# A second place for the packed token rows of an attention and expert kernel

## The edit

`xn`, `xT` and `rope_sb` become parts of one tile, `early`, of the same size. Its first 2080 words are a second place for the packed rows, over `xn`, `xT` and the first 32 words of `rope_sb`. Sequences 0 and 2 use the first place, 1 and 3 the second. `slot_u` has two tables, and the semaphores of the rows become four, one for each place and half. The waits of `row_high`, `set_slots` and `set_gates` now are for the sequence before the last one, so those of sequence 1 go. `xg` moves to behind the second place. The constant column of each place is set by two memsets on GpSimd, each waited for: those of the first place in the prologue, where two stood before without a wait, those of the second in step 2, behind `scale_v` and ahead of sequence 0's first sends.

```diff
@@ -151,9 +151,11 @@
-        xn = sb("xn", [P, NT, E])
-        xT = sb("xT", [P, L])
-        rope_sb = sb("rope_sb", [P, 4, 512])
+        early = sb("early", [P, NT * E + L + 4 * 512])
+        xn = early[:, 0:NT * E].rearrange("p (t e) -> p t e", e=E)
+        xT = early[:, NT * E:NT * E + L]
+        rope_sb = early[:, NT * E + L:].rearrange("p (a f) -> p a f", f=512)
@@ -188,15 +190,17 @@
-        slots, slot_u = sb("slots", [P, 2, NT]), sb("slot_u", [P, 2, NT], U32)
+        slots, slot_u = sb("slots", [P, 2, NT]), sb("slot_u", [P, 2, 2, NT], U32)
...
-        pay = sb("pay", [P, 2, CH, 2, RW])
-        pay16 = pay[:, :, :, :, 0:P].bitcast(F16).rearrange("p h t k (d two) -> p h t k d two", two=2)
+        pay_sb = sb("pay", [P, 2, CH, 2, RW])
+        pay = pay_sb[:, :, :, :, :], early[:, 0:4 * CH * RW].rearrange("p (h t k w) -> p h t k w", h=2, t=CH, k=2)
+        pay16 = [rows[:, :, :, :, 0:P].bitcast(F16).rearrange("p h t k (d two) -> p h t k d two", two=2) for rows in pay]
@@ -222,7 +226,7 @@
-        xg = rope_sb[:, :, :].rearrange("p a f -> p (a f)")[:, 0:UN * RW].rearrange("p (i w) -> p i w", i=UN)
+        xg = early[:, 4 * CH * RW:4 * CH * RW + UN * RW].rearrange("p (i w) -> p i w", i=UN)
@@ -251,12 +255,16 @@
+        def rows_out(c, h):
+
+            return ((S.rows_out00, S.rows_out01), (S.rows_out10, S.rows_out11))[c % 2][h]
@@ -317,8 +325,8 @@
-                for q in (S.rows_out0, S.rows_out1):
-                    sp.wait_ge(q, 16 * 2 * CH * (k + 1))
+                for h in range(2):
+                    sp.wait_ge(rows_out(k, h), 16 * 2 * CH * (k // 2 + 1))
@@ -376,10 +384,13 @@
+            def row_constants(place):
+                settle(pool.memset(pay[place][:, :, :, :, P - 1], 0.0))
+                settle(pool.memset(pay16[place][:, :, :, :, P - 1, 0], X_SCALE))
+
             def route_constants():
 
                 pool.memset(sel[:, :], 0.0)
-                pool.memset(pay[:, :, :, :, P - 1], 0.0)
@@ -389,7 +400,7 @@
-                pool.memset(pay16[:, :, :, :, P - 1, 0], X_SCALE)
+                row_constants(0)
@@ -456,8 +467,8 @@
-                    out=xs_d, out_offset=bass.IndirectOffsetOnAxis(ap=slot_u[:, k, t:t + 1], axis=0),
-                    in_=pay[:, h, t % CH, k, :], in_offset=None).then_inc((S.rows_out0, S.rows_out1)[h], 16)
+                    out=xs_d, out_offset=bass.IndirectOffsetOnAxis(ap=slot_u[:, c % 2, k, t:t + 1], axis=0),
+                    in_=pay[c % 2][:, h, t % CH, k, :], in_offset=None).then_inc(rows_out(c, h), 16)
@@ -491,6 +502,8 @@
+                if c + 1 == LAST:
+                    row_constants(1)
                 if c == 2:
                     for t in range(3):
                         send_rows(0, t)
@@ -559,9 +572,9 @@
-                if c:
-                    act.wait_ge((S.rows_out0, S.rows_out1)[h], 16 * 2 * CH * c)
-                act.activation(pay16[:, h, :, :, 0:P - 1, 0], bc(xn2[:, h, :, 0:P - 1], 2, 2), ACT.Copy,
+                if c >= 2:
+                    act.wait_ge(rows_out(c, h), 16 * 2 * CH * (c // 2))
+                act.activation(pay16[c % 2][:, h, :, :, 0:P - 1, 0], bc(xn2[:, h, :, 0:P - 1], 2, 2), ACT.Copy,
@@ -1292,9 +1305,9 @@
             def rows_sent(c):
-                if c:
-                    for q in (S.rows_out0, S.rows_out1):
-                        dve.wait_ge(q, 16 * 2 * CH * c)
+                if c >= 2:
+                    for h in range(2):
+                        dve.wait_ge(rows_out(c, h), 16 * 2 * CH * (c // 2))
...
```

More of the change, by code:

```diff
@@ L253, in sandwich_kernel @@
             "x2t_done", "x2t_copied", "lg_done", "lg_read", "masks", "sm_sub", "sm_exp", "prior_set",
-            "ranked", "rank_read", "counted", "slots_set", "meta_set", "rows_out0", "rows_out1", "listed", "cut_set",
+            "ranked", "rank_read", "counted", "slots_set", "meta_set", "rows_out00", "rows_out01", "rows_out10", "rows_out11", "listed", "cut_set",
             *(f"{k}_land{i}" for k in "gs" for i in range(UN)),
@@ L1231, in row_low @@
                 for k in range(2):
-                    ins = dve.scalar_tensor_tensor(out=pay16[:, h, :, k, 0:P - 1, 1], in0=xn2[:, h, :, 0:P - 1],
-                                                   scalar=X_SCALE, in1=pay16[:, h, :, k, 0:P - 1, 0],
+                    ins = dve.scalar_tensor_tensor(out=pay16[c % 2][:, h, :, k, 0:P - 1, 1], in0=xn2[:, h, :, 0:P - 1],
+                                                   scalar=X_SCALE, in1=pay16[c % 2][:, h, :, k, 0:P - 1, 0],
                                                    op0=ALU.mult, op1=ALU.subtract)
@@ L1304, in set_slots @@
                 rows_sent(c)
-                dve.tensor_copy(slot_u[:, :, :], slots[:, :, :]).then_inc(S.slots_set, 1)
+                dve.tensor_copy(slot_u[:, c % 2, :, :], slots[:, :, :]).then_inc(S.slots_set, 1)
             def set_gates(c):
@@ L1313, in set_gates @@
                 halves = lambda a: a.rearrange("p (h t) -> p h t", h=2)
-                dve.tensor_scalar(pay[:, :, :, 0, P + 1], halves(gate1[:, :]), Y_SCALE, None, ALU.mult)
-                dve.scalar_tensor_tensor(out=pay[:, :, :, 1, P + 1], in0=halves(ex[:, NT * NX:]), scalar=Y_SCALE,
+                dve.tensor_scalar(pay[c % 2][:, :, :, 0, P + 1], halves(gate1[:, :]), Y_SCALE, None, ALU.mult)
+                dve.scalar_tensor_tensor(out=pay[c % 2][:, :, :, 1, P + 1], in0=halves(ex[:, NT * NX:]), scalar=Y_SCALE,
                                          in1=halves(gate1[:, :]), op0=ALU.mult, op1=ALU.mult)
-                dve.tensor_copy(pay[:, :, :, :, P].bitcast(I32),
+                dve.tensor_copy(pay[c % 2][:, :, :, :, P].bitcast(I32),
                                 dst_tab[:, 2 * NT * c:2 * NT * c + 2 * NT].rearrange("p (h t k) -> p h t k", h=2, k=2))\
```

## What the kernel has to compute

```python
x = x + layernorm(attention(layernorm(x)))     # 16 heads of 8, exp features, a linear attention
x = x + layernorm(experts(layernorm(x)))

def experts(x):                                # 8 experts, 512 hidden, the best 2 for each token
    probs = softmax(x @ gate_w.T + gate_b)
    vals, idx = top_k(probs, 2)
    h = relu(x @ w1[e] + b1[e])
    y = h @ w2[e] + b2[e]
    return sum over the two e of vals * y
```

## Baseline

| | us |
|---|---|
| median of 3 runs | 443.46 |
| the three runs | 445.66, 435.09, 443.46 |
| the profiled execution's own time | 436.62 |
| its span, first to last instruction | 434.4 |
| busy in the span: PE, DVE, ACT, POOL | 303.6, 303.5, 234.6, 244.4 |

### Its profile

One profiled execution on the slowest core, in us unless ns is written; L12 is line 12 of the kernel. 1 busy time (PEld: TensorE's weight loads), 2 busy tenths in 40 slices (PEclk: granted clock), 3 DMA queues, 4 the chain that ended last, 5 costly groups with the idle time before them and its releaser, 6 DMA issues.

```text
span 434.4 us, 9665 instructions
## 1 busy us (share of the span) xinstructions
PE 303.6 (70%) x3199; PEld 275.4 (63%) x3199; DVE 303.5 (70%) x998; ACT 234.6 (54%) x461; POOL 244.4 (56%) x280
## 2 busy tenths in 40 slices
PE   0949987999979989664955785466567998995000
PEld 0638867998968878652954774465456888885000
DVE  4688675977766768526779985499355777885693
ACT  0677577867962558306234452455345666774154
POOL 6473335346512266470776677647775576765284
PEclk9967988999985789555889889599889999999555
DMA  5900242200000001132110222212433232321843
GB/s 131 305 14 8 71 144 74 69 5 2 2 2 0 0 2 33 32 102 51 56 51 25 58 63 75 59 50 66 122 99 89 77 81 61 88 75 44 341 141 97
DMA packets 32497, 31.13 MB, mean 72 GB/s; under 512 B 5450, under 2 KB 26186, under 8 KB 32452
## 3 DMA queue, kind: packets, MB, share of 16 engines
q1 hardware_dynamic: 28132, 21.64, 17.6%
q0 software_dynamic: 4320, 8.92, 6.3%
HBM read 18.52 MB, written 12.01 MB: 70 GB/s over the span
## 4 chain that ended last, share of the span: by engine, by line
PE 33%; DVE 21%; POOL 15%; issue 14%; ACT 9%; DMA 5%; DVEq 2%; SPq 0%; ACTq 0%; POOLq 0%
POOL token_rows L458 8%; PE bank L875 4%; PE bank L849 4%; PE bank L810 4%; POOL y_rows L529 3%; PE bank L1110 3%; PE bank L1097 2%; PE bank L1095 2%; PE bank L1096 2%; PE bank L1112 2%; PE bank L1111 2%; DVE pay L1232 2%; PE bank L797 2%; DMA token_rows<-pay,slot_u 2%; DVE xn L1150 2%
## 5 line engine op out<-in xcount | busy, mean ns | idle before, releaser
L529 POOL DMA_INDIRECT y_rows<-rot,rope_sb x71 | 73.6, 1036 | 39.7 <-ACT rot L775 26.9
L1645 DVE SCALAR_TENSOR_TENSOR kphi<-bank,kphi 128x512 f16<-128x512 f32 x71 | 48.8, 688 | 41.5 <-ACT kphi L769 39.6
L458 POOL DMA_INDIRECT token_rows<-pay,slot_u x64 | 63.3, 989 | 19.0 <-issue 19.0
L1110 PE MATMUL bank<-kphi 128*128 128x128 f16 x284 | 53.0, 223 | 26.1 <-DVE kphi L1645 17.4
L1095 PE MATMUL bank<-kphi 128*128 128x128 f16 x284 | 54.1, 226 | 0.7 <-DVE kphi L1580 0.7
L1096 PE MATMUL bank<-kphi 128*128 128x128 f16 x284 | 54.0, 226 | 0.0
L1097 PE MATMUL bank<-kphi 128*128 128x128 f16 x284 | 53.9, 226 | 0.0
L1111 PE MATMUL bank<-kphi 128*128 128x128 f16 x284 | 53.0, 224 | 0.0
L1112 PE MATMUL bank<-kphi 128*128 128x128 f16 x284 | 53.0, 224 | 0.0
L769 ACT ACTIVATE kphi<-bank 128x512 f16<-128x512 f32 x71 | 42.4, 597 | 14.9 <-PE bank L1097 7.7
L775 ACT ACTIVATE rot<-bank,rope_sb 128x128 f32<-128x128 f32 x71 | 26.1, 368 | 42.0 <-PE bank L1113 38.5
(11 more groups left out here) (192 smaller groups left out, 856.8 us busy)
## 6 DMA issues: line engine op xcount, KB each, us to landing
stage<-in_w SPq DMA_DIRECT2D x24, 256.0 KB, 3.7
rope_sb<-token_rows SPq DMA_DIRECT2D x71, 65.0 KB, 1.9
wt<-y_rows SPq DMA_DIRECT2D x8, 512.0 KB, 6.4
out<-x_sb SPq DMA_DIRECT2D x8, 256.0 KB, 2.2
y_rows<-rot,rope_sb POOLq DMA_INDIRECT x71, 2.4
token_rows<-pay,slot_u POOLq DMA_INDIRECT x64
token_rows<-qT SPq DMA_DIRECT2D x8, 65.0 KB
x_sb<-in_x SPq DMA_DIRECT2D x1, 512.0 KB, 3.7
```

Source lines behind the costliest of these rows:

```text
L458: pool.indirect_dma_start(out=xs_d, out_offset=bass.IndirectOffsetOnAxis(ap=slot_u[:, k, t:t + 1], axis=0), in_=pay[:, h, t % CH, k, :], i ...
L529: pool.indirect_dma_start(out=y_d, out_offset=bass.IndirectOffsetOnAxis(ap=xg[:, i, P:P + 1].bitcast(U32), axis=0), in_=y_sb[:, i, :], in_ ...
L1110: pe.matmul(dst, h_high, high, start=(c == 0), stop=False, skip_group_check=True)
L1645: dve.scalar_tensor_tensor(out=hid[:, i % 2, 1, :], in0=H_BANK[i % 2][:, :], scalar=0.0, in1=hid[:, i % 2, 0, :], op0=ALU.max, op1=ALU.sub ...
```

## Timing with the edit

Run time went down by 2.5%.

The changed kernel takes 424.96 us, the median of four runs (423.77 to 433.87), beside 439.64 for the kernel before on the same chip (435.09 to 445.66). The ratio is 0.975 (95% interval 0.9704 to 0.9795): faster, inside the range, and 2 us from the forecast. Of these runs, 443.46 and 445.66 of before and 433.87 of the changed kernel belong to a slower state that the comparison leaves out, so the base is 435 to 437 us, and not the middle between two levels.

What follows compares the result with a forecast made beforehand. ScalarE's 26.2 us of waits for written rows were read as only partly bounding. Gains of 10.3 + 6.5 = 16.8 us gave 419.8 from the profiled execution, 426.7 from the median; the forecast was the middle, 423, range 412 to 434.

Steps and rivals of the forecast that it cites:

- The first removed wait: ScalarE at sequence 1's first half, last attention step: 5.52 us wait, but `place(1)` gains only 0.2 us.
- The second: ScalarE's 11.25 us wait at sequence 1's second half: `row_low` 10.7 us earlier, outputs 10.5 us earlier.
- The step, 10.3 us: Last attention step: gain taken between 10.0 and 10.5 us, memsets included; bounds 7 and 12.7.
- the limit set by GpSimd: Last attention step: y root cannot start before the sixth row issue, so at 195.3, 10.0 us earlier.
- my 0.55: Two added GpSimd memsets ahead of sequence 0's first rows delay `add_z` of sequence 2 by 0.55 us; bounds 0 and 1.1.
- rival 2: Among the expert blocks: nine packed GpSimd issues and the memset take 0.41 longer each, 4.1 us given back; chance 0.08.
- The blocks, 6.5 us: Without sequence 3's 8.44 us wait, output issues 11 to 18 take 13.2 us instead of 19.76; bounds 0 and 8.4.
- rival 1: Only the last step gains; blocks behind 15 wait for loads; 426.3 us from the profiled execution; chance 0.14.
- The shift stays to the loop and the end: Behind output issue 18 GpSimd already paced, so the blocks' 6.5 us gain was to last to the end.
- Rival 3: TensorE's half level reaches through the outputs and first blocks: 3.3 us lost in the step, 423.1 us; chance 0.12.
- Rival 4: GpSimd's queue bounds both stretches and the memsets lengthen it: slower, 437.2 to 437.7 us; chance 0.05.
- Cost 0: Places moved in SBUF and the second slot table: no cost; bounds 0.1 us to either side.

Runs made afterwards that it cites:

- The second wait put back: Changed kernel with ScalarE's wait for sequence 0's second half restored at sequence 1's second half; ratio to before 0.9902.
- the last waits put back: Changed kernel with ScalarE's waits for sequence 2's rows restored at sequence 3; ratio to before 0.9834.
- the two versions with sends moved: Changed kernel, memsets and tile 5's sends ahead of the y root: 0.9686; also with two semaphores and one end addition moved to VectorE: 0.9594.
- the kernel with moved weights: Changed kernel with VectorE's low weights of expert 7 moved to directly ahead of expert 8's; third send no longer stretched, first still 2.08 us; no ratio given.
- Run again: The changed kernel once more, unedited; ratio to before 0.9712, last addition 1.43 us earlier than in the first profile.
- two semaphores: Changed kernel with two semaphores for written rows instead of four, one for each place; ratio to before 0.970.

## Review

### Why the prediction was right or wrong

**What the waits cost: right.** The first removed wait is worth 0.8 us at `place(1)` and not 5.5, because the rank matmuls are late next, and the memsets take that back: `place(1)` stands at 16.56 before and 16.55 after. The second carries the step. `row_low` came 10.6 us earlier on VectorE (32.97 to 22.40; I had 10.7), the outputs 10.6 (41.14 to 30.57; I had 10.5).

**The step, 10.3 us: wrong, 7.7 at its end.** The step that failed is the limit set by GpSimd: "its y root can't start before the sixth row issue". That limit was named, but the six issues were taken over at the 0.96 us that they had while VectorE stood for 10.50 us. That standing was their cover. With VectorE at work they took 1.13 and 1.47 us more (2.09 and 2.43), 2.6 together, and the y root gained 40.08 - 32.66 = 7.4 instead of 10.0. The memsets took 0.2 more than my 0.55 (z root (2): 9.73 - 8.96 = 0.77), so that `place(1)` did not gain its 0.2; the y root, which follows its sixth send without the 0.17 us of issue that I had, gives about as much back. From there on GpSimd has no slack, so all of it arrives at the z root. The second wait put back (no stretch), the last waits put back (one stretch less, that z root 2.17 us earlier) and the two versions with sends moved (51.02 and 50.86) show both halves of this.

This is rival 2's mechanism, at a place where I had not looked for it. I had asked about VectorE's copies among the blocks; here it is `row_low` and the low weights, each with two inputs in SBUF. The rows show that a send which starts inside one of them can last until 0.8 to 1.1 us behind the end of the run (186.21 + 2.09 against 187.23; 189.87 + 2.43 against 191.46). The Trainium skill ("SBUF — State Buffer", section "Who interferes with whom") states the rule: a VectorE instruction with two SBUF inputs contends with a GpSimd instruction that reads SBUF, and the order of issue decides who blocks. It adds, as inferred, that making descriptors for a DMA isn't held up by VectorE's `tensor_tensor`; these two sends speak against carrying that over to the operations here. The trace agrees with the rule at these two sends, and where the send starts first (202.00 beside 202.18, 190.94 beside 190.99) neither is longer; at 203.26 and 206.82 of the kernel with moved weights it shows no full block.

**The blocks, 6.5 us: 5.1 in the stretch, 3.9 to the end.** From output issue 11 to 18 it is 19.77 - 14.64 = 5.1. No issue waited longer for its output than the issuing takes, so rival 1 is out. The missing 1.44 us stand in the rows: over 0.96, the issues at 264.28, 265.76, 270.43, 272.11, 273.67 and 277.50 have 0.21, 0.32, 0.42, 0.30, 0.04 and 0.15, 1.44 in sum. That is rival 2 where I put it, at a third of its 4.1, but only in part beside the copies that I had named: the issues at 265.76 and 270.43 start inside VectorE's `row_low` of sequence 3 (264.88 to 266.25 and 270.24 to 271.60), those at 264.28 and 272.11 inside copies of weights. Run again, the stretch took 14.12. The rest was lost behind it: from 25 to 34 the changed kernel takes 16.22, 15.31 run again, the kernel before 14.47. "The shift stays to the loop and the end" was too sure. Over all traces, output issue 5 to 70 takes 149.11 to 149.83 us in the four with the wait at block 15, and 144.47 to 146.89 in the ten without it, so 2.2 to 5.4 are left of the 6.5. In the changed kernel's first profile, TensorE ran at 0.53 from 315 to 319 and blocks waited for loads; which came first I can't tell.

**Rival 3** came true in its place, with 6.76 for 5.29 us of the first two outputs, and set nothing here: the y root and the z root behind it stood in GpSimd's own queue, and with outputs of 5.48 us (two semaphores) that z root came at 54.34.

**Rival 4** had the right queue: of the stretch between the two z roots that it names, GpSimd's last y root and last z root have no idle time ahead of them any more, though its first y root still waits 4.23 us. But the waits had covered only part of what it bounds: the step ends 7.7 us earlier, not later.

**"Cost 0" for semaphores: wrong, 2.45 us.** The prediction spoke of the second slot table and never of the semaphores, nor of anything behind the last output. The end part went from 4.70 to 7.15 by GpSimd's drain, and four semaphores in the kernel before alone do that.

**The base.** The forecast of 423 is the sum on the profiled execution (419.8) and 3.2 us for a base in the middle between 436.62 and 443.46. No work in the kernel stands for these 3.2 us. They made good part of what the sum had too much, so it is luck that the forecast came within 2 us; the sum alone was 5.5 us too low.

### What to carry to other kernels

A wait that goes also takes away the quiet beside which other engines' durations were measured; ask which rows were read while the waiting engine stood, and what they become when it works. When a change packs one queue, place its issues into that queue's own idle time: here two sends and two memsets, moved ahead of one root, brought the z root of the next sequence 3.3 us forward (54.16 to 50.86, with two sends stretched in either). And read the rows behind the last useful instruction: they are part of the time.

### What was not expected of the hardware

GpSimd's drain at the end of the program takes 6.14 to 8.67 us, repeats within 7 ns for one set of semaphores in kernels of the same order (8.583 to 8.590 in eight profiles of the changed kernel and its variants with four), and is longer when GpSimd's row transfers signal four semaphores than with two, though eight add almost nothing. It can be moved under other work by letting GpSimd finish first: 1.75 us earlier gave 1.24 us.

A row send beside VectorE's operations with two inputs in SBUF depends on a few tenths of a microsecond: 0.05 us ahead of them it keeps its 0.96 us, 0.28 us into them it took 2.43. So the same step differed by 1.70 us at its y root between two kernels that are alike up to there.
